# SyncE issues the stores of turned tiles in the first product, merged with its adjacency loads

## The edit

SyncE's loop of loads is unrolled over all chunks, and the stores are put between the loads in a fixed order. GpSimd's loop of stores is gone, as are the no-ops between waits; ahead of its loads for the second product GpSimd now waits until ScalarE has summed its last rows. The number, shape and destination of all transfers stay.

```diff
         @block.sync
         def _(sp):
-            def load_natural(c, par, m):
-                for u in range(NAT_UNITS):
-                    s = u % 4
-                    if not (isinstance(c, int) and c == 0 and u < 4):
-
-                        before = c * NAT_UNITS + (u - 4) + 1
-                        sp.wait_ge(tr_done, before * TPC)
-                        sp.nop(nofuse=True)
-                        sp.wait_ge(rows_summed_dve, before * ROW_PIECES)
-                        sp.nop(nofuse=True)
-                        sp.wait_ge(rows_summed_act, before * ROW_PIECES)
-                    for b in range(TPC // PAIR):
-                        sp.dma_start(nat[s][:, b * PAIR:(b + 1) * PAIR, :],
-                                     adj[bass.ds(c * CHUNK + b * BLOCK, BLOCK), u * CHUNK:(u + 1) * CHUNK]
-                                     .rearrange("(p j) k -> p j k", j=PAIR)).then_inc(nat_loaded[s], 16)
-                    if isinstance(c, int) and c == 0 and u + 1 < X_PARTS:
-                        load_x0(sp, u + 1)
-            each_chunk(sp, load_natural)
+            def load_natural(c, u):
+                s = u % 4
+                if c > 0 or u >= 4:
+                    before = c * NAT_UNITS + (u - 4) + 1
+                    sp.wait_ge(tr_done, before * TPC)
+                    sp.wait_ge(rows_summed_dve, before * ROW_PIECES)
+                    sp.wait_ge(rows_summed_act, before * ROW_PIECES)
+                for b in range(TPC // PAIR):
+                    sp.dma_start(nat[s][:, b * PAIR:(b + 1) * PAIR, :],
+                                 adj[c * CHUNK + b * BLOCK:c * CHUNK + (b + 1) * BLOCK, u * CHUNK:(u + 1) * CHUNK]
+                                 .rearrange("(p j) k -> p j k", j=PAIR)).then_inc(nat_loaded[s], 16)
+                if c == 0 and u + 1 < X_PARTS:
+                    load_x0(sp, u + 1)
+
+            def store_unit(c, u, part):
+                k0, k1 = STORES[part]
+                s = (c * UPC + u) % 2
+                sp.wait_ge(low_done, c * KT + KEPT + u * UNIT + k1)
+                cols = slice(k0 * 2 * CHUNK, k1 * 2 * CHUNK)
+                sp.dma_start(at_dram[c, u, :, cols], stage_flat[s][:, cols]).then_inc(stage_stored[s][part], 16)
+
+            for u in range(4):
+                load_natural(0, u)
+            for c in range(NCH):
+                load_natural(c, 4)
+                load_natural(c, 5)
+                store_unit(c, 0, 0)
+                load_natural(c, 6)
+                store_unit(c, 0, 1)
+                store_unit(c, 1, 0)
+                load_natural(c, 7)
+                store_unit(c, 1, 1)
+                for u in range(4):
+                    if c + 1 < NCH:
+                        load_natural(c + 1, u)
+                    if u < 3:
+                        store_unit(c, u + 2, 0)
+                        store_unit(c, u + 2, 1)
...
-            def store_units(c, par, m):
-                for u in range(UPC):
-                    s = (par * UPC + u) % 2
-                    for part, (k0, k1) in enumerate(STORES):
-                        pool.wait_ge(low_done, c * KT + KEPT + u * UNIT + k1)
-                        pool.nop(nofuse=True)
-                        cols = slice(k0 * 2 * CHUNK, k1 * 2 * CHUNK)
-                        pool.dma_start(at_dram[bass.ds(c, 1), u, :, cols].rearrange("c p n -> (c p) n"),
-                                       stage_flat[s][:, cols]).then_inc(stage_stored[s][part], 16)
-            each_chunk(pool, store_units)
-
...
+            pool.wait_ge(rows_summed_act, NCH * NAT_UNITS * ROW_PIECES)
             for c in range(NCH):
```

## The program it belongs to

```python
def reference(x, adj, ...):
    # L0: out = adj @ (scale[:, None] * (adj @ (x @ w0))) + bias0
    x = _layernorm(x + L0(x, d_list, adj, adj, w0, filt, bias0))
    # L1: relu((inv_deg * A') @ x @ W1.T + b1), A' = alpha * adj + (1 - alpha) * I
    x = _layernorm(x + L1(t, x, adj, alpha, W1, b1))
    # L2: z from D^-1/2 adj D^-1/2 x, the 4 nearest rows of z added to adj, then the same product again
    x = _layernorm(x + L2(x, adj, wz, bz, w2, b2, 1, 4))
    # L3: relu([x, adj @ x] @ W3.T + b3)
    x = _layernorm(x + L3(x, adj, W3, b3))
    return x                                     # [4096, 128] float32
```

## The kernel as it stood

| | before |
|---|---|
| time, median of 3 runs | 1442.22 us (1441.72 to 1444.9) |
| profiled execution: time, span | 1442.61 us, 1441.1 us |
| TensorE busy, granted clock | 1392.3 us (97%), 0.994 |
| VectorE, ScalarE, GpSimd busy | 838.2, 446.7, 243.3 us |
| transfers | 407.51 MB, mean 283 GB/s |

### One profiled run, no edit

One profiled execution on the slowest core, in us unless ns is written; L12 is line 12 of the kernel. 1 busy time (PEld: TensorE's weight loads), 2 busy tenths in 40 slices (PEclk: granted clock), 3 DMA queues, 4 the chain that ended last, 5 costly groups with the idle time before them and its releaser, 6 DMA issues.

```text
span 1441.1 us, 20234 instructions
## 1 busy us (share of the span) xinstructions
PE 1392.3 (97%) x7269; PEld 775.9 (54%) x7269; DVE 838.2 (58%) x1319; ACT 446.7 (31%) x956; POOL 243.3 (17%) x356
## 2 busy tenths in 40 slices
PE   6999999999999999999999998999999969999997
PEld 6888887877544444544444544333333424444454
DVE  7877776666223523433322269999999566555044
ACT  5766665655200000000000047555555200000011
POOL 2111110011001100000000001111111277774000
PEclk9999999999999999999999999999999999999999
DMA  9999988997999879989778523014443889999861
GB/s 347 399 373 389 367 327 313 327 320 252 369 378 344 329 279 399 401 319 330 300 281 319 226 71 123 20 40 134 135 136 126 330 325 350 387 393 392 354 243 62
DMA packets 111681, 407.51 MB, mean 283 GB/s; under 512 B 11680, under 2 KB 28064, under 8 KB 90096
## 3 DMA queue, kind: packets, MB, share of 16 engines
q1 hardware_dynamic: 81456, 317.22, 59.1%
q0 software_dynamic: 19728, 73.71, 13.4%
q10 hardware_dynamic: 10416, 15.47, 2.9%
HBM read 339.77 MB, written 66.58 MB: 282 GB/s over the span
## 4 chain that ended last, share of the span: by engine, by line
PE 65%; DVE 22%; DMA 7%; ACT 2%; issue 2%; POOL 1%; SPq 0%; ACTq 0%; DVEq 0%; POOLq 0%
PE acc L1182 9%; PE acc L1184 9%; PE acc L1183 9%; DVE hT L1067 8%; PE pt L1250 5%; DVE wT L1068 5%; PE pt L1182 4%; PE pt L1183 4%; PE pt L1184 4%; DMA region<-in_adj 4%; DVE wz_sb L1068 3%; PE acc L1230 2%; PE acc L1234 2%; PE acc L1232 2%; PE pxT L1222 1%
## 5 line engine op out<-in xcount | busy, mean ns | idle before, releaser
L1250 PE MATMUL pt<-ident,region 128*128 128x128 f32 x1024 | 243.4, 278 | 11.7 <-DMA region<-in_adj 10.1
L1182 PE MATMUL acc<-region,yop 128*128 128x512 f16 x581 | 221.2, 381 | 3.4 <-DMA region<-at_scratch 3.3
L1184 PE MATMUL acc<-region,yop 128*128 128x512 f16 x581 | 221.1, 381 | 0.0
L1183 PE MATMUL acc<-region,yop 128*128 128x512 f16 x581 | 221.0, 380 | 0.0
L1250 PEld LDWEIGHTS pt<-ident,region 128*128 128x128 f32 x1024 | 200.3, 196 | 38.4 <-issue 8.9
L1013 DVE SCALAR_TENSOR_TENSOR region<-pt,region 128x512 f16<-128x512 f32 x200 | 136.2, 687 | 75.5 <-ACT region L662 75.2
L708 ACT ACTIVATE region<-pt 128x512 f32<-128x512 f32 x256 | 132.8, 602 | 114.2 <-PE pt L1345 46.4
L662 ACT ACTIVATE region<-pt 128x512 f16<-128x512 f32 x200 | 118.1, 596 | 110.0 <-PE pt L1250 97.5
L1067 DVE MAX8 hT<-region 128x8 f32<-128x4096 f32 x32 | 141.2, 4414 | 3.0 <-ACT region L708 2.9
L630 ACT ACTIVATE std<-mv,eps_ln 128x4 f32<-128x4 f32 x32 | 9.5, 298 | 344.8 <-DVE mv L846 344.8
L1338 PE MATMUL pt<-yop 128*128 128x512 f16 x256 | 97.4, 380 | 8.1 <-ACT region L708 7.2
(11 more groups left out here) (238 smaller groups left out, 2221.7 us busy)
## 6 DMA issues: line engine op xcount, KB each, us to landing
region<-at_scratch SPq DMA_DIRECT2D x162, 1280.0 KB, 7.8
region<-in_adj SPq DMA_DIRECT2D x128, 512.0 KB, 7.5
at_scratch<-region POOLq DMA_DIRECT2D x40, 768.0 KB, 6.9
at_scratch<-region POOLq DMA_DIRECT2D x40, 512.0 KB, 6.6
region<-at_scratch SPq DMA_DIRECT2D x76, 256.0 KB, 2.7
region<-at_scratch ACTq DMA_DIRECT2D x4, 1280.0 KB, 9.1
x_scratch<-xout ACTq DMA_DIRECT2D x16, 256.0 KB, 11.1
gath_all<-x_scratch POOLq DMA_DIRECT2D x12, 256.0 KB, 5.5
```

The lines of the kernel that those rows point to most:

```text
L1182: nc.tensor.matmul(into, y[:, 0, kt, :], high, start=(kt == first_tile), stop=False)
L1183: nc.tensor.matmul(into, y[:, 0, kt, :], low, start=False, stop=False)
L1184: return nc.tensor.matmul(into, y[:, 1, kt, :], high, start=False, stop=(kt == last_tile))
L1250: ins = nc.tensor.transpose(pt[kt % 4][:, t * P:(t + 1) * P], nat[u % 4][:, t, b * BLOCK + j:(b + 1) * BLOCK:PAIR], ident[:, :])
```

## A guess before measuring

TensorE was taken to bound the first product after its start; minus 1 to 2 us from waits, plus about 1 us for stores behind loads and nothing later gave 1441.5 us, range 1436 to 1447.5 us.

## On the chip

Change in run time: +0.52%.

The changed kernel takes 1448.21 us (median of 8 runs, 1446.63 to 1451.47) against 1440.85 us (8 runs, 1437.77 to 1444.9) before: a ratio of 1.0052, with a 95% interval of 1.0037 to 1.0066. It is slower by about 7.4 us. Its profiled execution took 1448.48 us, with a span of 1446.8 us; that of before had 1441.1 us.

A forecast was written before the change was run, and what follows sets the result against it.

The forecast's parts named there:

- the merged order makes hardly any load wait for a store that is released later: SyncE's merged program: hardly a load waits for a store released later, so no new blocking was seen; no size given.
- nothing in the later 1,070 us: After the first product, the first 370 us or so: the change was to alter nothing there.
- about 1 us for a store that stands behind loads in one queue: First product, transfers full: a store behind a pair of loads in one queue was to add about 1 us.
- 1 to 2 us won from the waits: First product: minus 1 to 2 us from waits; TensorE passed on 1.4 us of ScalarE's store waits, 0.9 us for loads.
- the way to a slower time: First three chunks: stores behind 1 MB of loads land after 9 us, 0.5 us in some ten units, about 1447 us.
- a median landing of 6.1 us: Stores of the first product: landed 6.1 us after issue, taken to fit the time a store may take.
- the 9 us that a store may take: First chunk: seven turned tiles at about 7.9 per 10 us, estimated as about 9 us for a store to land.
- The margin of 3 us: Stores of the first product: 3 us over between the 6.1 us landing and the about 9 us allowed.
- TensorE bounds the stretch: First product after its start: TensorE bounds almost everywhere, busy 39.3 of 40 us from 120 to 160 us.
- The chances of the first product to gain: First product: nearly all gain lies in the start and the first chunk; what a store can win is small.

## Review

### Why the prediction was wrong

1441.5 us was predicted, with a range of 1436 to 1447.5 us and 0.27 for slower; 1448.21 us came, 7.4 us above the kernel before. The cause has two parts. SyncE's program now holds the loads of the second product until the last stores of the first are out (2.85 us with this alone), and the stores, which now share one queue with the loads, land too late for the stage buffer that ScalarE has to write again (2.5 us with this almost alone).

**The step that failed first: that the merged order makes hardly any load wait for a store that is released later.** It looked at the adjacency loads, where that holds. But SyncE also issues the loads of the second product, and the diff leaves them, in program order, behind the last stores of the first. Before, the first of them went out at 354.5 us; after, at 374.3 us, while the transfers sagged to 105 to 161 GB/s between 355 and 370 us. TensorE then waited 2.4 us for them at 382 us, and its mean granted clock was 0.71 from 380 to 385 us, part of it at 1.2 GHz. One wait added to the kernel before, which holds just these loads, made it slower by 2.85 us (1444.39 against 1441.54 us, ratio 1.0024, interval 1.0012 to 1.0036). Putting the first two of them back ahead of the last stores brought the changed kernel to 1443.56 us, some 4.5 us down. So this part is worth about 3 to 4.5 us. Eight traces agree on what it costs at first: from the last row sums of the eighth chunk to the first layer norm of the second product it takes 33.5 to 34.1 us in the four with the loads held, and 29.5 to 30.3 us in the four without. How much of these 4 us lasts differs between executions, because all kernels stall once more for such loads at 462 to 474 us. Before, that stall was 3.3 us with a mean clock of 0.66 behind it; the changed kernel had 1.5 us at the full clock in its first trace, where 3.5 us came back, and 3.2 us in its second, where 0.3 us did. The prediction's "nothing in the later 1,070 us" was wrong for the same reason: part of this loss falls behind the first product.

**The second step was mis-sized: about 1 us for a store that stands behind loads in one queue, and 1 to 2 us won from the waits.** The mechanism was named, as the way to a slower time (0.5 us in some ten units, 5 us in all, 1447 us), but held for the less likely case. ScalarE's waits for stores rose from 12.3 us to 19.8 us up to 400 us, in ten waits instead of six; it may not write a stage buffer before its store has landed, and VectorE and TensorE follow it. TensorE's waits through VectorE rose from 1.4 to 5.3 us from 60 us on, at 85, 125, 168 and 215 us, and from 3.3 to 5.4 us in the first 60 us. The estimate set a median landing of 6.1 us, taken over 60 to 400 us and over the larger stores alone, against the 9 us that a store may take. But the stores that count are those of the first chunk and at the ends of the next four, where the transfers are full: in the first chunk the medians were 6.7 to 7.5 us before and 9.3 us after, and the two stores ahead of the longest wait, at 160 to 166 us, took 8.3 and 8.5 us before and 9.5 and 10.8 us after. The margin of 3 us was not there. The kernel with the first two loads of the second product put back keeps mostly this part and stays 2.5 us above before, with an interval that just reaches zero (0.9996 to 1.003). The changed kernel stayed 3.5 us above the one with only the held loads. So this part is about 2.5 to 3.5 us, less firmly than the first. The traces speak for it too: the row sums of the eighth chunk closed at 371.5 to 374.6 us in the four with a shared queue and at 366.3 to 370.7 us in the three with GpSimd's stores. It is smaller than the 5 us that the prediction gave its way to slower; that 1447 us came close to 1448.21 us is in part luck, as the held loads were not in it.

Each part alone cost 2.85 and 2.5 us, 5.3 us together; the whole change measured 6.4 and 7.4 us. Whether the two parts strengthen each other, or the medians scatter by the 1 to 2 us between, is open.

**Why a shared queue makes them late, and that the other order tried does not repair it.** With the stores in ScalarE's queue, a hardware queue too, they landed in 6.4 to 7.0 us from 60 to 200 us (7.7 and 8.3 us in the shared queue), ScalarE waited for them 2.5 us in all, and the fourth chunk closed at 169.2 us (170.7 before, 173.4 changed). The total of that kernel, 1451.36 us, says nothing on it, as ScalarE stood still for 5.8 us at a repeat of its loop. With two queues the loads wait, up to 14.7 us to landing before and 10.5 us after; they have the time, as they go into four buffers ahead of TensorE, which waited for them only 0.9 us from 60 to 400 us. With one queue both wait much alike, and the stores, whose buffer is needed again some seven tiles later, do not have that time. The section "Queues, rings and completion order" of the page "DMA: Bandwidth & Descriptors" of the Trainium skill says that each DMA engine takes the queues that have work in turn, and that it takes up the descriptors of one queue in ring order. The trace agrees: in the first chunk the median load landed in 10.5 us and the median store in 6.7 to 7.5 us while they had two queues, and in 7.8 and 9.3 us in one. When SyncE issued the stores ahead of the loads instead, ScalarE's waits for stores from 60 to 400 us fell to 1.2 us (16.4 us with the change), but TensorE waited 6.2 us for loads, and the time was 1449.41 us.

**What the prediction had right.** TensorE bounds the stretch, and the adjacency loads did not come later: in the full stretch they landed in 7.0 instead of 7.6 us. The chances of the first product to gain were indeed small. Neither is the unrolled program a cause: with it and GpSimd's stores the time was 1439.48 us, a ratio of 0.9993 (0.998 to 1.0007).

Open is how much of each figure is the clock. The trace of the changed kernel has a mean clock of 0.66 from 170 to 175 us, just behind the stall of 1.9 us at 169 us, which is 1.7 us of work (0.34 of 5 us); its second trace has the stall there (1.0 us) but not the drop, and still closes the product 4.2 us late.

### What to carry to other kernels

When work moves to an engine's instruction stream, list all that the engine issues after the last moved piece, too, in the next stage: a wait for late work holds back early work that needs nothing of it, and an idle transfer stretch just ahead of a stage change is its mark. Two kinds of transfers with different slack did better here in two queues while the transfers were full; a shared one gave the urgent kind no preference here, and the program order that gave it some held back the other. Size such a wait with the landing time and the slack of the stretch where the transfers are full, not with a median over the whole stage.

### What the runs showed of the hardware

Moving the 80 stores from GpSimd's queue to a hardware queue that they had to themselves made them land at most slightly sooner (6.4 and 7.0 us against 7.7 and 7.5 us, 60 to 200 us; a second kernel with GpSimd's stores had 6.7 and 7.6 us), so the queue of GpSimd itself had cost these large stores little.

Short stalls cost more than their length in some executions: behind TensorE's waits of 1.9 us at 169 us and 2.4 us at 382 us in the changed kernel the mean granted clock of 5 us was 0.66 and 0.71, while the five stalls of 0.2 to 1.1 us that the kernel with the held loads has between 377 and 395 us left it at 1.00, and so did one of 1.7 us at 215 us in the second trace of the changed kernel.
